# Two-layer graph attention: the dense rows of layer 1 in groups of two tiles in place of four

**Trace summary.** How to read it: one execution, slowest core, us unless ns; L and a number is a source line. 1 busy time by engine, 2 the same in 40 slices (tenths; PEclk the granted TensorE clock), 3 DMA queues, 4 the chain that set the end, 5 groups by cost and what they waited for, 6 DMA issues and landing times. The chain is left out here.

```text
span 1907.1 us, 37816 instructions
## 1 busy us (share of the span) xinstructions
PE 1677.5 (88%) x13955; PEld 1386.8 (73%) x13955; DVE 1220.3 (64%) x4587; ACT 996.2 (52%) x1442; POOL 590.3 (31%) x563
## 2 busy tenths in 40 slices
PE   6888999999999999999999497677788897978688
PEld 5646888888888888888888385556575675756466
DVE  6597999888899888674543486653443335535244
ACT  5986666556666556766662484532333324333232
POOL 0000000000000000016666466765536446545552
PEclk9998999999999999999999799878888798988689
DMA  8519988888988889889995453433233223323221
GB/s 288 182 52 387 364 314 319 309 315 332 359 324 309 304 323 362 327 337 383 383 379 151 132 131 109 137 110 82 72 89 92 78 71 110 85 79 101 73 78 60
DMA packets 140834, 404.99 MB, mean 212 GB/s; under 512 B 25633, under 2 KB 89506, under 8 KB 107938
## 3 DMA queue, kind: packets, MB, share of 16 engines
q1 hardware_dynamic: 114914, 335.73, 48.2%
q0 software_dynamic: 25792, 67.70, 12.8%
HBM read 363.24 MB, written 40.12 MB: 212 GB/s over the span
## 5 line engine op out<-in xcount | busy, mean ns | idle before, releaser
L1001 PE MATMUL banks<-HV,adjT 128*128 128x257 f16 x8192 | 939.6, 274 | 17.1 <-DVE adjT L666 9.5
L1001 PEld LDWEIGHTS banks<-HV,adjT 128*128 128x128 fp8e4 x8192 | 793.1, 98 | 148.8 <-DVE HV L696 23.1
L1736 PE MATMUL banks<-Vp,adjp 128*128 128x257 f16 x2560 | 531.1, 288 | 106.9 <-issue 73.1
L1736 PE MATMUL banks<-Vn,adjn 128*128 128x257 f16 x2560 | 531.3, 288 | 64.5 <-issue 63.6
L1321 POOL DMA_INDIRECT gat<-h_of_layer,rec x376 | 413.1, 1099 | 335.1 <-DVE sacc L1609 143.2
L451 ACT ACTIVATE adj_f<-adj_i 128x2048 fp8e4<-128x2048 int32 x256 | 480.6, 1899 | 5.9 <-DMA adj_i<-in_adj 5.7
L1357 ACT ACTIVATE adjn<-h1bc,nh 128x512 fp8e5<-128x512 f32 x320 | 210.5, 718 | 356.5 <-remote 220.3
L1736 PEld LDWEIGHTS banks<-Vp,adjp 128*128 128x128 fp8e4 x2560 | 258.0, 102 | 181.9 <-issue 126.3
L1736 PEld LDWEIGHTS banks<-Vn,adjn 128*128 128x128 fp8e4 x2560 | 258.5, 102 | 131.9 <-issue 86.5
L432 POOL DMA_DIRECT2D HV<-x_after_layer x44 | 28.0, 635 | 778.9 <-DVE rank L928 743.4
L1528 DVE TENSOR_SCALAR adjp<-pkg 128x512 uint16<-128x512 uint16 x140 | 32.6, 294 | 225.6 <-remote 151.6
(11 more groups left out here) (172 smaller groups left out, 1480.6 us busy)
## 6 DMA issues: line engine op xcount, KB each, us to landing
adj_i<-in_adj SPq DMA_DIRECT2D x256, 1024.0 KB
h_of_layer<-hh SPq DMA_DIRECT2D x64, 129.0 KB
hs<-h_of_layer SPq DMA_DIRECT2D x64, 129.0 KB
xt<-in_x SPq DMA_DIRECT2D x64, 128.0 KB
packed_adj<-pk SPq DMA_DIRECT2D x64, 128.0 KB
x_after_layer<-x SPq DMA_DIRECT2D x64, 128.0 KB
HV<-in_x SPq DMA_DIRECT2D x14, 512.0 KB, 8.7
gat<-h_of_layer,rec POOLq DMA_INDIRECT x376
```

The costliest lines, as they stand in the source:

```text
L1001: last = nc.tensor.matmul(acc[b][:, 0:DV], adjT_h[:, b, i, q, :, h], V0[:, jb, s, 0:DV], start=(jb == 0 and s == 0), stop=(jb == T - 1 and ...
L1736: mm = nc.tensor.matmul(bank[2 * i + part][:, 0:DV], m[:, i * P:(i + 1) * P], V[:, j, s, 0:DV], start=(j == 0 and s == 0), stop=(j == T - ...
```

**Starting point.**

- median of 3 runs: 1901.52 us
- profiled execution: its own time: 1908.97 us
- its span: 1907.1 us
- mean granted TensorE clock: 0.929
- PE busy: 1677.5 us (88%)
- DVE busy: 1220.3 us (64%)
- ACT busy: 996.2 us (52%)
- POOL busy: 590.3 us (31%)

**Task.**

```python
def _L1_gnn_ref(h, adj, a):
    d = h.shape[1]
    h1 = h @ a[:d]
    h2 = h @ a[d:]
    e = leaky_relu(h1 + h2.T, negative_slope=0.01)
    attention = softmax(where(adj > 0, e, -9e15), axis=1)
    return attention @ h

h = maximum(_layernorm(x), 0.0)
x = x + _L0_gnn_ref(h, adj, L0_gnn_W, L0_gnn_a)
h = maximum(_layernorm(x), 0.0)
x = x + _L1_gnn_ref(h, adj, L1_gnn_a)
```

**Change tried.** G is 2 in place of 4, so the 20 dense tiles make ten groups instead of five. A group still has 16 stages of four key tiles, so there are 160 stages in place of 80. A stage has 32 matmuls in place of 64, masks are 256 columns wide in place of 512, and a group fills four PSUM banks. The small early arrays, which shared the storage of `x1g`, get a buffer of their own, since `x1g` is now too small for them. The 44 sorted tiles are the same.

```diff
-        G = 4
+        G = 2
         NG = T // G
         NGD = SP0 // G
         GC = G * P
...
             x1g = sb("x1g", [P, G, D], f32)
             evn = hs[:, :, 0:D]
-            early = x1g[:, :, :].rearrange("p g n -> p (g n)")
+            early = sb("early", [P, 13 * T], f32)
...
                 def take_sums(g):
                     dve.wait_ge(unit_used, (g * NC + NC) * 2)
                     nc.vector.tensor_tensor(den2[:, :, :], ab[:, :, bass.ds(g * G, G)],
-                                            banks[:, :, D].rearrange("p (g s) -> p s g", s=2), ALU.mult)\
+                                            banks[:, 0:2 * G, D].rearrange("p (g s) -> p s g", s=2), ALU.mult)\
                         .then_inc(den2_ready, 1)
```

**Outcome.** Run time went up by 2.3%.

The changed kernel takes 1945.88 us, the median of ten runs, against 1900.78 us for the kernel before, also ten runs: slower, ratio 1.0229 with a 95% interval of 1.0197 to 1.0261; the ratio leaves out one slow execution of 1963.28 us, which the median of ten includes. The profiled execution took 1950.13 us, its span is 1948.2 us, and its mean granted clock 0.933.

What follows compares the result with a forecast made beforehand. Layer 1's dense matmuls were taken to bound the end. Terms of -41 us (first group), +81 (moved matmuls) and +17 (boundaries), plus a few for the lower clock, gave about +57: 1958 us, range 1918 to 1990.

Steps and rivals of the forecast that it cites:

- The first group does not halve, because V is made in it: First dense group, layer 1: V is made in every stage whatever the width; about 164 us becomes 123, 41 saved.
- The 512 matmuls that moved cost 158 ns each, 81 us: Behind the first dense group: the other 512 matmuls move there and keep the pace of 158 ns, 81 us added.
- Five more boundaries at 3.4 us, 17 us: Ends of dense groups, where TensorE waits for sums: five more at 3.4 us each, 17 us added.
- Masks of 256 columns stay under TensorE behind the first group: Later dense groups: ScalarE's 640 signs at 0.45 us and VectorE's about 3 us a stage stay under TensorE's 5 us.
- Shorter stages would shorten the bursts of gathers and halve the issue idle time of 136.7 us: Dense matmuls: gathers spread, half of 136.7 us of issue goes, giving about 1890 us; faster by over 1%: 0.05.

**Why the prediction was right, and where its terms were off.**

The main cause of the loss: only in the first group do VectorE and ScalarE make Vp and Vn (together V, the weighted copies of h), about 52 us of busy time on each engine, and that work does not shrink with the group. A first group of four tiles hides it under 1,024 matmuls; one of two tiles has 512 matmuls and waits for it. The other 512 matmuls are then paid in full behind it. Four runs show it. With the first group alone wide again, the kernel took 1896.5 us against 1883.1 us before on the same chip (ratio 1.0082) in place of a ratio of 1.0229. With the gathers left out, groups of two still lost 34.7 us (1713.65 against 1678.92 us): the first group fell by 29.0 us only (121.3 to 92.3), while 56.8 us of matmuls were added behind it. With the gathers left out and V, with its loads, made for every second key tile, the narrow first group fell to 66.3 us and the kernel to 1683.24 us, 4.3 us above groups of four without gathers, as far as two chips can be compared.

The prediction named this mechanism: V is made in every stage of the first group whatever its width, so the group does not halve, and 512 matmuls move behind it. Its sizes, point by point:

- **The first group does not halve, because V is made in it.** This was forecast, and it is right. The size was off: the forecast was 123 us with the gap behind it, and it took 109.9. It scaled the wide group by the work of a VectorE stage alone, from 9.0 to 6.8 us. Both figures were too high, as VectorE was busy for 6.9 and 5.1 us a stage (110.4 and 81.5 us in 16 stages), but their ratio, 0.76, was near the measured 0.74. What the ratio missed is that the wide group was also slowed by its gathers: GpSimd was busy for 107 of its 156 us, and without gathers it took 121.3 us. Of the narrow group's 106 us the run without gathers took off 14 us only. So the first group, which now has 39 gathers in place of 81, shrank by 54 us with its gap and not by 41. Of these 54 us, 4.5 are the gap itself, which fell from 8.04 to 3.51 us.
- **The 512 matmuls that moved cost 158 ns each, 81 us.** Right within what one trace can tell: behind the first group a matmul took 162.5 ns with all waits (748.6 us for 4,608) where it took 158.2. The 4.3 ns more make up about 20 us over all 4,608.
- **Five more boundaries at 3.4 us, 17 us.** A boundary is TensorE's wait for the sums at the end of a group. This term was mis-sized. The 13.7 us for four boundaries held one of 8.04 us, after the first group, and three of about 1.9. In the changed kernel one is 3.51 us and each of the others about 1.6. Behind the first group that is 12.8 us for eight where it was 5.7 for three, 7.1 us more and not 17. A mean over four unequal waits was taken for the price of one more. Without gathers, where none of the wide kernel's four is longer than 2.1 us, all boundaries together rise by 8.3 us (7.9 to 16.2).
- **Masks of 256 columns stay under TensorE behind the first group.** Right: VectorE and ScalarE are busy for 37 and 33 us of 78 to 86 us in a narrow group, and without gathers TensorE never waits there for masks.
- **Shorter stages would shorten the bursts of gathers and halve the issue idle time of 136.7 us** (TensorE waits there for nothing that the profile shows)**.** This was the way in which the change could have won. It did not open: the idle time was 150.4 us. Behind the first group, it rose from 107.0 to 129.3 us. The windows view of that stretch, before and then changed (its length, then busy time and count of PE, PEld, DVE, ACT and POOL, then granted clock, DMA share and GB/s):

```profile
1250.11:1898.30 648.19, 533.88 (x4096) 412.58 (x4096) 281.99 (x786) 217.33 (x473) 336.11 (x323) 0.86 0.30 84
```

```profile
1192.12:1941.10 748.98, 604.44 (x4608) 463.82 (x4608) 353.41 (x1186) 304.50 (x813) 371.09 (x371) 0.87 0.30 83
```

So the 100.7 us behind the first group are 70.6 us of busy TensorE, 22.3 us of issue idle time and 7.1 us of boundaries, with under 1 us of rest. The forecast had 98 us there, 81 for the matmuls and 17 for the boundaries. That it came so near is partly luck: the boundaries were set 10 us too high and the matmuls 13 us too low, chiefly because issue idle time grew by 22.3 us where an eighth more matmuls at the old pace would have brought 13.4.

The sum of the traces is -54.3 us for the first group with its gap and +100.7 behind it, 46.4 us; timed it is 45.1. The forecast of +57 was too high by 12 us, and the first group's gain, set 13 us too low, is what it had wrong. About 10 us of the loss appear only with gathers, by a difference between two chips; whether they come from the gathers that left the first group is not settled. Nor is it shown what the 13.4 us are that remained with the first group wide.

**What to carry to other kernels.**

Before a tile or group is made smaller, look for work that is done once, under the first group: it needs enough matmuls to hide under, and that number does not shrink with the tile. Here, without gathers, about 52 us of work on each of two engines left TensorE waiting 4.3 us in the first group under 1,024 matmuls and 27.8 us under 512. Size the first group by that work and choose the others freely. Take a wait's price from its single occurrences, not from a sum over its places: here the first was four times the others. And follow a wait to its start: of the 27.5 us that the trace lists as waiting for VectorE's masks in the changed kernel's first group, 12.3 were a load of h that stood behind another load in SyncE's queue, which waited for GpSimd's scatter, which came behind gathers.

**What the runs showed of the hardware.**

Two things were not expected.

The 376 gathers that GpSimd issues cost 204 us of 1883 (1678.92 us without them, ratio 0.8909, 0.8849 to 0.8970), although VectorE's adds stayed in. With them, the later wide groups took about 156 to 166 us, without them 113.6, and the issue idle time is gone from the list of what TensorE waited for. The granted clock of such a group is 0.84 to 0.87 with them and 1.00 without. In the kernel before, the timeline shows how TensorE goes on in pieces of three to five matmuls while gathers follow one another every 1.25 us:

```profile
1285.25 0.95 POOL L1321 DMA_INDIRECT gat<-h_of_layer,rec  x1 [0.30 <-issue]
1286.01 0.13 PEld L1736 LDWEIGHTS banks<-Vp,adjp 128*128 128x128 fp8e4 x2 [1.41 <-issue]
1286.02 0.61 PE L1736 MATMUL banks<-Vp,adjp 128*128 128x257 f16 x2 [0.93 <-issue]
...
1287.76 0.95 POOL L1321 DMA_INDIRECT gat<-h_of_layer,rec  x1 [0.30 <-issue]
1288.14 0.38 PE L1736 MATMUL banks<-Vn,adjn 128*128 128x257 f16 x1 [1.30 <-issue]
```

By what path a gather stops TensorE is open; no run here took apart the gathers' data, descriptors and signals.

Loading of instructions does not explain that idle time. One instruction queue, with packets of 16 KB, moved this from 1070 us on, the kernel before first, then the changed one:

```profile
q8 instruction: 48, 0.79, 0.4%
```

```profile
q8 instruction: 10, 0.16, 0.1%
```

The kernel before without gathers moves the same 48 packets, and TensorE has no issue idle time there; the changed kernel moves 10, and has 150.4 us of it. The count follows TensorE's loop over the groups behind the first: 10 also in the narrow kernel without gathers. That the queue is TensorE's is inferred from this; the profile does not name its owner. A wide group's loop body holds 1,024 matmuls and as many weight loads, a narrow one's half of that. The Trainium skill, page "Runtime: NRT & Kernel Launch", section "Instruction fetch mechanics", gives TensorE's instruction memory as 2048 instructions. The two counts of packets are in line with that, as the wide body with its waits is larger and the narrow one smaller; that a body which fits is kept from pass to pass is not shown by itself.
